# Reordering the projection stage and splitting attention into single key blocks

### What is the reference?

```python
# attention: 16 heads of 64, 4096 tokens, model width 1024
x = x + layernorm(attn(layernorm(x)))
x = x + layernorm(ffn(layernorm(x)))

def attn(x):
    q, k, v = split(x @ wqkv)
    q, k = rope(q, pos), rope(k, pos)
    probs = softmax(q @ k.T / 8 + causal)
    return (probs @ v) @ wo

def ffn(x):                  # every linear: activations rounded to 8 bit per row,
    g = silu(bitlinear(x, w_gate))     # weights to -1, 0, 1 times the mean of |w|
    return bitlinear(g * bitlinear(x, w_up), w_down)
```

### Which lines change?

In the first stage, chunks after the first run key and value units in turn, then queries, and the first chunk runs keys, values, queries. The key weights come in four pieces, the value weights next, the query weights last; positions are loaded second, the angles are computed on VectorE instead of GpSimd, and the rotation tables have one semaphore for each quarter. Buffers of the first stage are laid out anew, so that the constants for attention's key buffers and the first query buffer are written in the course of the first stage, and the first head's keys and queries are loaded once the rotated ones are stored. In attention a unit is one key block of 512 columns: three score banks, six slots for the exponentials, a context matmul two units behind its scores, and two context banks used in turn. The sums of the later weights take one piece in eight units, where it was one in four key blocks, and the three scales are computed one by one. The row maxima of a head's last row block are handed on within the next head's maxima.

```diff
--- before.py
+++ after.py
...
+FIRST = [(kind, j) for kind in "KVQ" for j in range(4)]
+LATER = [(kind, j) for j in range(4) for kind in "KV"] + [("Q", j) for j in range(4)]
+
+
+def units(c):
+    return LATER if c else FIRST
+
+
+def slot_of(c, kind, j):
+
+    return units(c).index((kind, j)) % 3 * 1024
+
+
+def before_unit(c, i):
+
+
+    cc, ii = (c, i - 3) if i >= 3 else (c - 1, i + 9)
+    if cc < 0:
+        return None, 0
+    kind, j = units(cc)[ii]
+    return kind, 4 * cc + j + 1
...
 M_ORDER = []
-for s_ in range(4):
-    chunks = [(4 * s_ + j, c) for j in range(4) for c in range((4 * s_ + j) // 2 + 1)]
-    M_ORDER += chunks[:3] + ([(s_ - 1, None)] if s_ else []) + chunks[3:]
-M_ORDER += [(3, None)]
-NM = len(M_ORDER)
+for h_ in range(H):
+    for s_ in range(4):
+        chunks = [(h_, 4 * s_ + j, c) for j in range(4)
+                  for c in range((4 * s_ + j) // 2 + 1)]
+        late = [(h_, s_ - 1, None)] if s_ else [(h_ - 1, 3, None)] if h_ else []
+        M_ORDER += chunks[:4] + late + chunks[4:]
+M_ORDER += [(H - 1, 3, None)]
+NM = len(M_ORDER) // H
 NG = 40
+NB = 2 * NG
...
     esP = ExitStack()
-    sp = esP.enter_context(nc.psum_tensor("sp", [128, 2048], F32))
-    acc = esP.enter_context(nc.psum_tensor("acc", [128, 512], F32))
+    sp = esP.enter_context(nc.psum_tensor("sp", [128, 1536], F32))
+    acc = esP.enter_context(nc.psum_tensor("acc", [128, 1024], F32))
     mp = [esP.enter_context(nc.psum_tensor("mp%d" % i, [128, 512], F32))
           for i in range(3)]
     esP.close()
...
-        for t in range(4):
+        for t in range(8):
             load_x(t)
-        e.dma_start(pos[:], pos_h.ap()).then_inc(d_pos, 16)
-        for t in range(4):
-            load_x(t + 4)
...
                 store_rot(8 * c + r)
-                if r % 2 == 0 and c + 1 < NCH:
-                    t = 4 * (c + 1) + r // 2
-                    if t + 4 < NKB:
-                        load_x(t + 4)
+                if r < 4 and c + 2 < NCH:
+                    load_x(4 * (c + 2) + r)
 
 
         for p in range(4):
             e.wait_ge(d_ks[p], 16 * 2 * NCH)
-        e.wait_ge(d_vs[0], 16 * 2 * NCH)
-        e.wait_ge(d_vs[1], 16 * 2 * NCH)
-        e.wait_ge(t_v, NKB)
-        e.wait_ge(s_ws, NWA)
...
-            e.dma_start(qT[b][64:66, :], zero_h.ap()).then_inc(d_k[b], 16)
+            if h >= 3:
+                e.dma_start(qT[b][64:66, :], zero_h.ap()).then_inc(d_k[b], 16)
...
+
         e.wait_ge(g_kb, 1)
         load_kq(0)
+        e.wait_ge(t_q, 4 * NCH)
         load_kq(1)
+        e.wait_ge(d_vs[0], 16 * 2 * NCH)
+        e.wait_ge(d_vs[1], 16 * 2 * NCH)
         load_v(0)
         scale_sums(0)
...
+        for g in range(4):
+            e.dma_start(bass.AP(wkS, g * 256, [[8192, 128], [1024, 8], [1, 256]]),
+                        wk_h.ap().rearrange("(a p) f -> p a f", p=128)
+                        [:, :, g * 256:(g + 1) * 256]).then_inc(d_wk[g], 16)
+
         def load_wx(w, w_s, done):
             e.dma_start(bass.AP(w_s, 0, [[8192, 128], [1024, 8], [1, 1024]]),
                         w.ap().rearrange("(a p) f -> p a f", p=128)
                         ).then_inc(done, 16)
 
-        load_wx(wk_h, wkS, d_wk)
+        load_wx(wv_h, wvS, d_wv)
 
         def rstd(n, mv, o, rs, done):
...
-
         load_wx(wq_h, wqS, d_wq)
-        load_wx(wv_h, wvS, d_wv)
-
-        e.wait_ge(d_pos, 16)
-        e.wait_ge(s_inv, 1)
...
+
+
+        for g in range(4):
+            e.wait_ge(d_tab[g], 16 * 8)
+        e.drain()
+        for b in range(3):
+            e.memset(kT[b][64:128, :], 1.0)
+        e.memset(qT[0][64:128, :], 0.0)
+        e.drain().then_inc(g_kb, 1)
         for t in range(4, NKB):
             e.wait_ge(v_mv, t + 1)
             rstd(t, mva, (t % 2) * 2, rsa, g_rs)
 
 
-        e.wait_ge(t_v, NKB)
+        e.wait_ge(t_q, 4 * NCH)
+        e.drain()
+        for b in range(1, 3):
+            e.memset(qT[b][64:128, :], 0.0)
+        e.drain()
+        for b in range(2):
+            e.memset(vP[b][:, NKB * 130:NKB * 130 + 64], 0.0)
+        e.memset(tri[:], 0.0)
+        e.drain().then_inc(g_kb, 1)
...
-        for i, t_s in ((0, sinT), (1, cosT)):
-            e.wait_ge(s_tab, i + 1)
-            for g in range(4):
+        e.wait_ge(s_tab, 2)
+        for g in range(4):
+            for i, t_s in ((0, sinT), (1, cosT)):
                 for j in range(4):
                     e.dma_start(t_s[j * 32:j * 32 + 32,
                                     g * 1024:(g + 1) * 1024],
                                 tab[g * 32:g * 32 + 32,
                                     i * 1024:(i + 1) * 1024]
-                                ).then_inc(d_tab, 16)
+                                ).then_inc(d_tab[g], 16)
+            turned(g)
         e.wait_ge(g_cst, 1)
-        load_w(0)
-        load_w(1)
         for c in range(NCH):
-            for j in range(3):
-                weight_sum(3 * c + j)
-                if c + 1 < NCH:
-                    turned(4 * c + 4 + j)
-            for t in range(4 * c, 4 * c + 4):
-                values(t)
-                if t > 0:
-                    store_v(t - 1)
-                if t == 4 * c and c + 1 < NCH:
-                    turned(4 * c + 7)
+            for i, (kind, j) in enumerate(units(c)):
+                if kind == "V":
+                    t = 4 * c + j
+                    values(t)
+                    if t > 0:
+                        store_v(t - 1)
+                if i in (3, 5, 7, 9) and c + 1 < NCH:
+                    turned(4 * c + 4 + (i - 3) // 2)
+                if i in (1, 5, 8, 10) and 1 <= c <= 6:
+                    weight_sum(4 * (c - 1) + (1, 5, 8, 10).index(i))
+            if c == 0:
+                load_w(0)
+                load_w(1)
         store_v(NKB - 1)
...
-            e.wait_ge(t_pv, NG * h + 2 * (s_ + 1) * (s_ + 2))
+            e.wait_ge(t_pv, NB * h + 4 * (s_ + 1) * (s_ + 2))
             if h >= 2:
                 e.wait_ge(g_cn, h - 1)
             e.activation(st[h % 2][0:65, s_ * 512:(s_ + 1) * 512],
-                         acc[0:65, :], AF.Copy).then_inc(s_ev, 1)
+                         acc[0:65, s_ % 2 * 512:s_ % 2 * 512 + 512],
+                         AF.Copy).then_inc(s_ev, 1)
...
-        e.wait_ge(g_kb, 1)
+        e.wait_ge(d_tab[3], 16 * 8)
+        for p in range(4):
+            e.wait_ge(d_ks[p], 16 * 2 * NCH)
         load_wb(0)
-        for n in range(NG * H):
-            h, s_, m = group(n)
-            o = max(0, m - 4 * s_) * 128
-            e.wait_ge(t_qk, n + 1)
-            if n >= 3:
-                e.wait_ge(t_pv, n - 2)
-            e.activation(
-                bass.AP(pt, (n % 3) * 1024 + o,
-                        [[3072, 128], [512, 2], [1, 512 - o]]),
-                bass.AP(sp, (n % 2) * 1024 + o,
-                        [[2048, 128], [512, 2], [1, 512 - o]]),
-                AF.Exp, scale=0.125).then_inc(s_exp, 1)
-            if m == 0 and n > 0:
+        for u in range(NB * H):
+            h, s_, kb = key_block(u)
+            o = max(0, kb // 2 - 4 * s_) * 128
+            e.wait_ge(t_qk, u + 1)
+            if u >= 6:
+                e.wait_ge(t_pv, u - 5)
+            e.activation(pt[:, u % 6 * 512 + o:u % 6 * 512 + 512],
+                         sp[:, u % 3 * 512 + o:u % 3 * 512 + 512],
+                         AF.Exp, scale=0.125).then_inc(s_exp, 1)
+            if kb == 3 and u > 3:
                 evacuate(h if s_ else h - 1, (s_ - 1) % 4)
-            if n % 2 == 1 and n // 2 < NWB:
-                piece_sum(n // 2)
+            if u % 8 == 1 and u // 8 < NWB:
+                piece_sum(u // 8)
         evacuate(H - 1, 3)
 
         for i in range(16):
...
+        angles(0)
         for t in range(4):
             stats(t)
             normalise(t)
+            if t == 1:
+                angles(1)
         for c in range(NCH):
             for r in range(8):
-                if c + 1 < NCH and r % 2 == 0:
-                    stats(4 * (c + 1) + r // 2)
-                if c == 0 and r == 0:
-                    e.wait_ge(d_tab, 16 * 32)
+                if c + 1 < NCH and r < 4:
+                    stats(4 * (c + 1) + r)
+                if c % 2 == 0 and r == 0:
+                    e.wait_ge(d_tab[c // 2], 16 * 8)
                 rotate(c, r)
-                if c + 1 < NCH and r % 2 == 0:
-                    normalise(4 * (c + 1) + r // 2)
+                if c + 1 < NCH and r < 4:
+                    normalise(4 * (c + 1) + r)
...
+            for i, (kind, j) in enumerate(units(c)):
+                user, count = before_unit(c, i)
+                if user == "K":
+                    e.wait_ge(v_kr, count)
+                elif user == "Q":
+                    e.wait_ge(v_qr, count)
+                elif user == "V":
+                    e.wait_ge(s_ve, count)
+                if kind == "K":
+                    keys(j, i % 3 * 1024)
+                elif kind == "Q":
+                    queries(j, i % 3 * 1024)
```

(235 more changed lines are left out.)

102 lines of the change are left out of this document (32 added, 70 removed).

### What does the profiler show before the change?

How to read it: one execution, slowest core, us unless ns; L and a number is a source line. 1 busy time by engine, 2 the same in 40 slices (tenths; PEclk the granted TensorE clock), 3 DMA queues, 4 the chain that set the end, 5 groups by cost and what they waited for, 6 DMA issues and landing times.

```text
span 2286.2 us, 34104 instructions; the slowest of 8 cores (2266.0 to 2286.2 us)
## 1 busy us (share of the span) xinstructions
PE 1905.7 (83%) x9856; PEld 925.6 (40%) x9856; DVE 1488.5 (65%) x2542; ACT 931.8 (41%) x1207; POOL 688.6 (30%) x1090
## 2 busy tenths in 40 slices
PE   2588888577778888888888988559999999999997
PEld 1344444232334444444444444224444444444443
DVE  1567775378767778888888888045566555665453
ACT  1232333143667776666666666502221222222121
POOL 4000000205346655666666666510000000000000
PEclk9699999888899999999999999879999999999999
DMA  9756553263465642424243432322222231222211
GB/s 210 221 162 179 177 170 116 74 129 117 130 171 157 164 130 70 105 82 109 81 96 84 107 92 71 80 65 60 47 60 51 56 65 47 60 60 51 47 33 46
DMA packets 208944, 230.58 MB, mean 101 GB/s; under 512 B 146720, under 2 KB 163488, under 8 KB 199552
## 3 DMA queue, kind: packets, MB, share of 16 engines
q1 hardware_dynamic: 172224, 106.63, 20.0%
q10 hardware_dynamic: 23424, 63.06, 9.2%
q0 software_dynamic: 13120, 58.72, 8.8%
HBM read 177.64 MB, written 33.95 MB: 93 GB/s over the span
## 4 chain that ended last, share of the span: by engine, by line
PE 59%; DVEq 13%; DVE 11%; issue 7%; DMA 5%; ACT 2%; POOL 1%; ACTq 1%; POOLq 1%; SPq 0%
PE lp L1328 11%; PE dp L1342 10%; PE sp L1258 9%; PE acc L1281 9%; PE mp L1238 8%; PE pj L1183 5%; DVEq L875 3%; DVE mc L944 3%; PE cp L1313 2%; DMA wb<-wdt 2%; PE pj L1134 2%; DVEq L1010 2%; DVEq L981 1%; ACT st L757 1%; DVE kst L877 1%
## 5 line engine op out<-in xcount | busy, mean ns | idle before, releaser
L944 DVE TENSOR_REDUCE mc<-mp 128x1 f32<-128x512 f32 (+1 forms) x1152 | 696.4, 656 | 170.8 <-PE mp L1242 95.6
L791 ACT ACTIVATE pt<-sp 128x1024 bf16<-128x1024 f32 (+3 forms) x640 | 568.9, 894 | 302.2 <-PE sp L1263 123.4
L1281 PE MATMUL acc<-pt,vP 128*128 128x512 bf16 (+3 forms) x1280 | 347.5, 354 | 88.4 <-ACT st L757 57.9
L1238 PE MATMUL mp<-kT,qT 128*128 128x512 bf16 (+1 forms) x1152 | 369.3, 378 | 40.6 <-DMA qT<-zeros 29.1
L1258 PE MATMUL sp<-qT,kT 128*128 128x512 bf16 (+3 forms) x1280 | 363.8, 357 | 4.0 <-DVE qT L937 4.0
L810 ACT ACTIVATE sgb<-lp,sgu 128x512 f32<-128x512 f32 x128 | 87.9, 687 | 478.9 <-PE lp L1328 478.9
L1328 PE MATMUL lp<-wgS,xqT 128*128 128x512 fp8e4 x1024 | 245.3, 383 | 36.8 <-DVE hbuf L1053 30.6
L1053 DVE SCALAR_TENSOR_TENSOR hbuf<-lp,sgu,sgb 128x512 f32<-128x512 f32 x128 | 95.7, 750 | 249.1 <-PE lp L1328 239.7
L1328 PE MATMUL lp<-wuS,xqT 128*128 128x512 fp8e4 x1024 | 243.0, 380 | 0.0
L1342 PE MATMUL dp<-wdS,hqT 128*128 128x512 fp8e4 x1024 | 225.0, 381 | 4.8 <-DVE outb L1042 4.8
L1281 PEld LDWEIGHTS acc<-pt,vP 128*128 128x128 bf16 x1280 | 116.6, 99 | 198.6 <-issue 136.2
(11 more groups left out here) (108 smaller groups left out, 2121.9 us busy)
## 6 DMA issues: line engine op xcount, KB each, us to landing
xin<-xp SPq DMA_DIRECT2D x32, 512.0 KB, 5.0
wt<-wgt ACTq DMA_DIRECT2D x16, 1024.0 KB, 6.7
wt<-wgt POOLq DMA_DIRECT2D x16, 1024.0 KB, 6.1
wb<-wdt ACTq DMA_DIRECT2D x64, 256.0 KB, 3.2
wt<-wut POOLq DMA_DIRECT2D x16, 1024.0 KB, 5.6
wt<-wdt POOLq DMA_DIRECT2D x16, 1024.0 KB, 5.4
v<-vst ACTq DMA_DIRECT2D x32, 260.0 KB, 2.1
vP<-v SPq DMA_DIRECT2D x8, 1040.0 KB, 11.9
```

Of the source, the lines that this page charges most:

```text
L791: e.activation(bass.AP(pt, (n % 3) * 1024 + o, [[3072, 128], [512, 2], [1, 512 - o]]), bass.AP(sp, (n % 2) * 1024 + o, [[2048, 128], [512, ...
L944: e.reduce_max(mc[:, j * 8 + c:j * 8 + c + 1], mp[n % 3][:, 0:w], axis=AX).then_inc(v_m, 1)
L1238: x = e.matmul(mp[n % 3][:, 0:w], q[:, i * 128:(i + 1) * 128], k[:, c * 512:c * 512 + w], start=True, stop=not last)
L1281: x = e.matmul(acc[:, o:512], vP[h // 2 % 2][:, vo:vo + 128], pt[:, po + o:po + 512], start=(m == 0 and a == 0), stop=(m == 4 * s_ + 3 and ...
```

### What were the times without the change?

| stretch (us), length | PE busy | DVE busy | ACT busy | POOL busy | PE clock | DMA share |
|---|---|---|---|---|---|---|
| 0 to 60, 60 us | 15.76 | 10.45 | 8.76 | 27.78 | 0.97 | 1.01 |
| 60 to 100, 40 us | 15.96 | 24.13 | 9.03 | 1.58 | 0.63 | 0.89 |
| 200 to 250, 50 us | 42.21 | 34.48 | 15.91 | 3.69 | 0.97 | 0.58 |
| 400 to 450, 50 us | 30.90 | 22.53 | 7.81 | 12.06 | 0.88 | 0.23 |
| 450 to 500, 50 us | 29.43 | 28.77 | 15.14 | 4.49 | 0.71 | 0.70 |
| 600 to 700, 100 us | 82.92 | 77.84 | 74.92 | 47.46 | 0.94 | 0.54 |
| 900 to 1000, 100 us | 87.78 | 86.73 | 64.22 | 62.06 | 0.98 | 0.39 |
| 1560 to 2286, 726 us | 683.21 | 404.12 | 152.87 | 37.97 | 0.99 | 0.23 |

### Did it help?

The kernel now needs 6.8% less time.

The changed kernel takes 2124 to 2129 us where the kernel before takes 2280 to 2284 us: the ratio is 0.9321, 95% interval 0.9299 to 0.9343, so it is 155 us or 6.8% faster.

A forecast was written before the change was run, and what follows sets the result against it. Three stretches, each with its own limit: TensorE and VectorE in turn, loads and fills, then TensorE's waits with VectorE limiting the gain. 42 + 12 + 20 + 36 = 110 us off 2284 us: 2174 us, range 2110 to 2230.

The forecast's parts named there:

- terms ahead of attention: Before attention: seven chunks 42 us, the first chunk 12 us and the way into attention 20 us less; 74 us.
- term for attention: In attention: second context bank and later context matmul take away waits of 49.5 and 18.3 us; 36 of 68 us counted.
- A chunk of the first stage: First stage: keys and values in turn let TensorE and VectorE work at once; about 40 us a chunk, 42 us in all.
- The first chunk: Start of the first stage, waiting for loads and tables at a DMA share near 1.0: new order wins about 12 us.
- The way into attention: Last value evacuation to first row maxima, 38.5 us, mostly GpSimd's fills and first head's loads: running earlier, 20 us less.
- caution towards VectorE: In attention: VectorE, 86.7 us busy in 100, limits how much of the removed waits comes through.
- The strongest way to a slower kernel: Attention: 168 ns more ScalarE time for each of 640 pairs, 107 us, all on TensorE's path: 2317 us; slower 0.03.

### Why was the prediction right, and which of its terms were off?

The prediction was 2174 us, 110 us faster than the kernel before, in a range of 2110 to 2230 us. The kernel takes 2124 to 2129 us, 155 us less. Direction and range were right, the range near its lower end. Its terms ahead of attention added up to what was measured by errors that cancel, and its term for attention, 36 us, was less than half of the 83 us won there; most of those 83 us come from waits that it had not priced, so that the range held was in part luck.

**The main cause of the outcome** is that TensorE, which runs its instructions in program order, waits less for the other engines in two stages of about equal weight, 75 us ahead of attention and 83 us in it. In the first stage, keys and values in turn let VectorE rotate while TensorE projects values: TensorE was busy for 130.09 of 150 us before and for all 150.00 after, and a chunk of 512 tokens fell from 46.34 to 36.40 us. With the projection units alone put back into the old order, keys, queries, values, the kernel lost 59 us. In attention TensorE stood for 150.0 us before and for 81.5 us after. These 83 us came from three rearrangements around the change that names it: the slower pace of the weight sums (undone alone, 42 us), the later handing on of the row maxima (36 us) and the second context bank (17 us). Undone together they cost 95 us (75 to 115 by the interval), which is their sum, and attention then took 991.3 us against 983.9 us in the kernel before. Beside the waits, the matmuls themselves got shorter: TensorE's granted clock rose from 0.93 to 1.00 in the first stage, some 4 of the 9.9 us of a chunk, and from 0.96 to 0.98 in attention, where TensorE's busy time fell by 15 of the 83 us.

**A chunk of the first stage: mechanism right, size too small.** The prediction counted 34.6 us of projections and about 2 us of transposes, and then expected 40 us, not trusting the alternation to hide all of VectorE's work. It hid all, with no VectorE instruction left on the chain of waits and the clock at 1.00, and the seven chunks gave 63 us, not 42.

**The first chunk: wrong.** It was to win 12 us from the reordered loads and tables, and won 0.5 us. The first rotation did start earlier, at 56.5 us where it was 73.5. But GpSimd's fills for attention, which the change moved up, wait there for the last rotation table, and the next normalisation waits behind the fills; TensorE stood for 18.57 us at that place. The trace is in the last section; no run tried the fills elsewhere.

**The way into attention: right in kind, read from the wrong row.** The prediction took it as 38.5 us and expected 20 us less. The 38.5 us ran from the last value evacuation to a row of the maxima that stood on the chain but was not their first. TensorE's wait for the first head's keys and queries was 29.1 us and fell to 15.5 us: 13.6 us won. The three terms ahead of attention (chunks, first chunk, way in) were forecast at 74 us and gave 75.4 us, with 2 us lost between the first row maxima and the first evacuation.

**Attention: the step that was wrong.** The prediction priced the gain by two waits of the context matmul, for the evacuation (49.5 us) and for the exponentials (18.3 us), and counted 36 of their 68 us. It was 83 us. The wait for the evacuation gave only 17 us, because VectorE sits right behind TensorE: with one bank again, 54.9 us of this wait came back and 32.0 us of TensorE's wait for the row maxima went away. The prediction's caution towards VectorE was right there. The wait for the exponentials, which the later context matmul was to remove, went only from 30.4 to 24.9 us over all heads: two units of one key block behind the scores is no later than one unit of two. What the prediction left out was larger. The trace of before held 50.2 us of waits ahead of the transposes that hand on the maxima, and 43.3 us in which ScalarE stood for a piece of weights with the exponentials behind it; the diff moved both, neither entered the sum, and undone alone they cost 36 and 42 us.

**The strongest way to a slower kernel** was 107 us more ScalarE time from single blocks, 2 x 595 ns for 1022 ns. The instructions do take 596 ns, but ScalarE's busy time in attention grew by 64 us only, from 645 to 709 us, and it had room, busy for 709 of 901.5 us. With the three rearrangements undone and the single blocks kept, attention was 7.4 us longer than before.

### What carries over to other kernels?

Where an engine runs in program order, price a reordering by every wait that stands ahead of its instructions, the small ones of side jobs too: a sum that waits for its own load costs what stands behind it, not its own length, so issue that load earlier or space the jobs by more than the load takes to land. A wait taken away is worth its length only if the next engine has room; look at that engine's busy share over the same stretch, and expect the wait to turn up there under another name. When two producers share one consumer, run their units in turn so that the slow consumer of one works during the other.

### What did the runs show of the hardware that was not expected?

The rotation tables took longer to land when they came earlier. They are 32 transfers of 128 KB, issued between 45 and 68 us before and between 27 and 48 us after; the last number is the median from issue to landing in us, before and after:

```profile
sinT<-tab ACTq DMA_DIRECT2D x16, 128.0 KB, 8.1
cosT<-tab ACTq DMA_DIRECT2D x16, 128.0 KB, 7.8
```

```profile
sinT<-tab ACTq DMA_DIRECT2D x16, 128.0 KB, 13.9
cosT<-tab ACTq DMA_DIRECT2D x16, 128.0 KB, 15.2
```

Why is not shown. The DMA engines were as busy at the one place as at the other (a share of 1.07 from 44 to 74 us before, 1.10 from 27 to 67 us after), so the load as a whole doesn't explain it. The weights that load beside the tables differ too: their queue moved the same 6.29 MB in 6240 packets in the first 100 us, where it was 3120. The chain of the changed kernel at this place:

```profile
47.90 19.24 DMA cosT<-tab
67.20 3.41 POOLq L579
70.69 3.50 POOL kT L581
...
81.09 1.75 POOL qT L582
```

The last one landed after 19.24 us; GpSimd had stood for its semaphore, then filled for 12 us, and the small operations for the next normalisation came behind that. TensorE's timeline shows how long it stood for them:

```profile
85.29 1.01 PE L1170 MATMUL tp<-idn,xn 128*128 128x128 bf16 x8 [18.57 <-DVE xn L859]
```

The pieces of weights are 256 KB each and landed in 2.6 us at best and 3.6 us at the median between 510 and 810 us with the sums at the old pace. The Trainium skill, "DMA: Bandwidth & Descriptors", section "Anatomy of one DMA — SWDGE (gpsimd) path", fits a fixed 2.0 us plus the bytes at 436 GB/s for a transfer on GpSimd's path, by which such a piece would take an estimated 2.6 us. These pieces are issued by ScalarE and not by GpSimd; the best of them, 2.6 us, comes to the same, and the median is 1 us longer.
